# A gated convolution block on eight cores: the first seven steps and the tail written out in another order

## The chip, the cores and the metric

The kernel runs on all 8 cores of one Trainium2 chip. Each core computes one half of the frequency rows of one of four batch entries, and no core waits for another. The metric is the device time of the slowest core in microseconds (us). A core has five engines that run side by side, each in the order of its own program: TensorE (PE, matrix products), VectorE (DVE), ScalarE (ACT), GpSimd (POOL), and SyncE (SP), which only starts DMA transfers here. They are tied together by semaphores.

## The reference

Input x has the shape (4, 128, 128, 512): batch, channels C, rows F, time T; H is 256.

```python
y = x * rsqrt(mean(x**2, axis=1) + 1e-6) * g_norm
ab = einsum('oc,bcft->boft', w_in, y) + b_in
a, b = ab[:, :H], ab[:, H:]
y = a * sigmoid(b)
y = conv_general_dilated(y, w_dw, padding=[(1, 1), (2, 0)], feature_group_count=H) + b_dw
y = silu(y)
out = x + einsum('co,boft->bcft', w_out, y) + b_out
```

## The kernel before, in words

A core has 64 output rows, worked on in 32 pairs of rows (PAIRS); the front part, which makes the gated rows that the convolution reads, has 33 (FRONTS, m = 0 to 32), since a row of margin is needed. Half the 256 gated channels (h = 0) are convolved on TensorE as a blocked product, the other half (h = 1) on VectorE, tap by tap.

The work on a pair m goes through these helpers, named in the code:

- SP `load(m)` brings x. ACT `square(m)`, PE `sum_squares(m)` and ACT or DVE `mean_squares(m)` give the mean squares as a row `ms_row`. SP `gather_ms(m)` turns it over the partitions, POOL `inverse_rms(m)` makes 1/rms of it, SP `send_rinv(m)` puts that into DRAM and `spread_rinv(m)` brings it back copied to all partitions (512 KB).
- `normalise(m)` multiplies x by it (DVE up to m = 2, POOL from 3 on). Every operand of TensorE is split in a high and a low part: ACT `xn_high`, `block_high`, `s1_high`, `z0_high` and POOL (for the first pairs DVE) `xn_low`, `block_low`, `s1_low`, `z0_low`. A product is then three passes.
- PE `project_b(m, h, r)` and `project_a(m, h)` are the first projection; ACT `tanh` and `half_up` make the sigmoid of b, DVE `gate0(m)` and `gate1(m)` multiply by it. The two parities of PSUM bank mean that a `project_b` waits for an earlier `tanh`.
- h = 0: SP `move_y(m)` (4 transfers) brings the gated rows to blocks, PE `conv(u)` convolves them (two to a pair, 36 matmuls each), ACT `silu_block(u)` adds the bias and the silu, SP `move_z(m, half)` (4 transfers) brings them back. `block_hi` and `block_lo` are the convolution's weights, built at the start in three parts (`build_high`, `build_low`); `conv(0)` waits for all of them.
- h = 1: ACT `first_tap(m)` and DVE `tap(m, 0..7)` are the convolution, each waiting for the one before it; ACT `silu_taps(m)` follows.
- PE `project_s1`, `project_z0` are the second projection, DVE `add_residual(m, r)` adds bias and x, SP `store(m, r)` writes a row.

What sets the order around the change: every engine's order is written out by hand as a list of such calls. Steps 8 to 29 stand in a loop `for s in range(8, 30)` on each engine, with one pair a turn. The calls ahead of the loop (the first seven steps) and behind it (the tail) are single lines. SP's list matters too: a transfer whose semaphore is not there yet holds back all that stand behind it. A call's waits stand in its own helper: for instance gather_ms(m) waits for mean_squares(m), and spread_rinv(m) for send_rinv(m), by these lines:

```python
                sp.wait_ge(ms_read, m - DIRECT + 1)
                sp.wait_ge(rinv_out[m % 2], 16 * moves(m))
```

The semaphores are the same whatever the order, so a call that is put early waits for its producer, and holds up its engine.

## Time and profile before

| | |
|---|---|
| time, median of 3 runs | 507.33 us (505.8 to 509.05) |
| profiled execution | 508.1 us, its slowest core's span 506.3 us |
| spans of the other cores | 502.3 to 505.1 us |
| PE, DVE | 475.8 us and 471.5 us busy, 94% and 93% |
| ACT, POOL | 437.8 us and 413.6 us busy, 86% and 82% |
| DMA | 85.61 MB, mean 169 GB/s |

The times in the rows count from the span's start on the slowest core. In timelines and in the chain a row has its start, its duration, the engine, the kernel's line and what it writes and reads; the bracket at the end says how long the engine was idle before it, and for whom it waited. The span is the time from the first to the last instruction.

### The profile page before, as it was taken

How to read it: one execution, taken by the hardware profiler on the slowest of the kernel's cores; microseconds unless marked ns; L12 is line 12 of the kernel's file. 1: busy time of each engine (PE TensorE's matmuls, PEld its weight loads, DVE VectorE, ACT ScalarE, POOL GpSimd, SP SyncE). 2: the span in 40 equal slices, each digit the busy share in tenths (PEclk: the TensorE clock that was granted, in tenths of full speed). 3: DMA queues.
4: the chain of work that ended last, by engine and by line, in shares of the span. 5: the costliest groups of instructions: out<-in, count | busy, mean ns of one | idle time of the engine just before them, and what ended most of it. 6: DMA issues, size and time to landing. Idle time of an engine off the chain costs nothing.

```text
span 506.3 us, 10477 instructions; the slowest of 8 cores (502.3 to 506.3 us)
## 1 busy us (share of the span) xinstructions
PE 475.8 (94%) x3738; PEld 360.5 (71%) x3738; DVE 471.5 (93%) x472; ACT 437.8 (86%) x587; POOL 413.6 (82%) x204
## 2 busy tenths in 40 slices
PE   3876898999999999999999998999999999999886
PEld 3344676777877777777877776778777777778672
DVE  4679998999999999999999998999999999989996
ACT  3488997999999999999999989999999999977741
POOL 2528788879999999999999979999999998975550
PEclk9999999999999999999999999999999999999999
DMA  8255465566578667767787786657667666544445
GB/s 223 75 168 139 125 164 127 170 144 188 172 210 192 180 195 191 173 193 167 193 208 163 191 174 171 192 165 195 166 210 192 192 175 187 138 128 119 96 107 205
DMA packets 66959, 85.61 MB, mean 169 GB/s; under 512 B 16860, under 2 KB 50396, under 8 KB 66908
## 3 DMA queue, kind: packets, MB, share of 16 engines
q1 hardware_dynamic: 66300, 84.31, 62.1%
q10 hardware_dynamic: 608, 0.64, 0.5%
q8 instruction: 30, 0.49, 0.4%
q14 instruction: 21, 0.17, 0.2%
HBM read 33.80 MB, written 16.90 MB: 100 GB/s over the span
## 4 chain that ended last, share of the span: by engine, by line
PE 79%; DMA 6%; POOL 5%; ACT 4%; issue 3%; SPq 2%; DVE 1%; POOLq 0%; ACTq 0%
PE p_c L1248 27%; PE p_b L1166 16%; PE p_a L1166 15%; PE p_o L1292 8%; PE p_o L1277 8%; PE p_c L1179 3%; DMA xr<-x 2%; POOL yb_lo L460 2%; DMA ms_sb<-ms_row 1%; DMA z<-rinv_dram 1%; POOL xn L445 1%; ACT zb L609 1%; ACT sig L573 1%; SPq L295 1%; PE p_tap L1196 1%
## 5 line engine op out<-in xcount | busy, mean ns | idle before, releaser
L987 DVE SCALAR_TENSOR_TENSOR p_tap<-y,par,p_tap 128x1024 f32<-128x1024 f32 (+1 forms) x244 | 290.4, 1198 | 9.5 <-ACT p_tap L620 4.9
L1248 PE MATMUL p_c<-yb_hi,block_lo 64*128 64x256 f32 x744 | 111.8, 295 | 4.0 <-POOL yb_lo L460 4.0
L1248 PE MATMUL p_c<-yb_hi,block_hi 64*128 64x256 f32 x744 | 105.6, 278 | 0.0
L1248 PE MATMUL p_c<-yb_lo,block_hi 64*128 64x256 f32 x744 | 105.5, 278 | 0.0
L573 ACT ACTIVATE sig<-p_b,bin_half 128x512 f32<-128x512 f32 x123 | 84.0, 683 | 11.2 <-PE p_b L1166 9.0
L1248 PEld LDWEIGHTS p_c<-yb_hi,block_lo 64*128 64x128 f32 x744 | 70.8, 185 | 26.6 <-issue 21.0
L460 POOL TENSOR_TENSOR yb_lo<-yb,yb_hi 128x1024 fp32r<-128x1024 f32 x32 | 70.5, 2202 | 16.8 <-ACT yb_hi L589 16.5
L476 POOL TENSOR_TENSOR z_lo<-z,z_hi 128x1024 fp32r<-128x1024 f32 x30 | 72.0, 2398 | 12.4 <-ACT z_hi L657 12.4
L468 POOL TENSOR_TENSOR s_lo<-s,s_hi 128x1024 fp32r<-128x1024 f32 x30 | 72.3, 2409 | 11.8 <-ACT s_hi L640 11.8
L445 POOL TENSOR_TENSOR xn<-xr,rinv_b 128x1024 f32<-128x1024 f32 x29 | 70.0, 2412 | 8.4 <-DMA rinv_b<-rinv_dram 8.0
L581 ACT ACTIVATE sig<-sig,half 128x1024 f32<-128x1024 f32 (+1 forms) x66 | 75.1, 1138 | 0.3
L437 POOL TENSOR_TENSOR rinv<-ms_sb,neg_half 128x8 f32<-128x8 f32 (+1 forms) x33 | 55.3, 1676 | 20.0 <-DMA ms_sb<-ms_row 12.1
L1248 PEld LDWEIGHTS p_c<-yb_lo,block_hi 64*128 64x128 f32 x744 | 71.2, 185 | 0.0
L1248 PEld LDWEIGHTS p_c<-yb_hi,block_hi 64*128 64x128 f32 x744 | 71.1, 185 | 0.0
L452 POOL TENSOR_TENSOR xn_lo<-xn,xn_hi 128x1024 fp32r<-128x1024 f32 x29 | 70.0, 2413 | 1.4 <-ACT xn_hi L563 1.4
L609 ACT ACTIVATE zb<-p_c,par 128x256 f32<-128x256 f32 x124 | 51.5, 467 | 11.0 <-PE p_c L1248 9.9
L1166 PE MATMUL p_b<-xn_hi,win_lo 128*128 128x512 f32 x123 | 51.9, 422 | 6.6 <-ACT sig L573 3.6
L1166 PE MATMUL p_a<-xn_hi,win_lo 128*128 128x512 f32 x130 | 54.0, 415 | 4.0 <-DVE y L954 3.1
L1166 PE MATMUL p_a<-xn_lo,win_hi 128*128 128x512 f32 x130 | 50.9, 392 | 0.0
L1166 PE MATMUL p_a<-xn_hi,win_hi 128*128 128x512 f32 x130 | 50.8, 391 | 0.0
L969 DVE SCALAR_TENSOR_TENSOR y<-p_a,par,sig 128x512 f32<-128x512 f32 x65 | 45.7, 746 | 3.2 <-PE p_a L1166 2.7
L620 ACT ACTIVATE p_tap<-y,par 128x1024 f32<-128x1024 f32 (+1 forms) x42 | 37.7, 913 | 12.6 <-DVE z L987 11.3
(125 smaller groups left out, 932.8 us busy)
## 6 DMA issues: line engine op xcount, KB each, us to landing
yb<-y SPq DMA_DIRECT2D x132, 128.0 KB, 4.3
xr<-x SPq DMA_DIRECT2D x32, 512.0 KB, 5.3
out<-xr SPq DMA_DIRECT2D x64, 256.0 KB, 2.8
rinv_b<-rinv_dram SPq DMA_DIRECT2D x30, 512.0 KB, 5.7
z<-zb SPq DMA_DIRECT2D x240, 64.0 KB, 2.5
y<-zb SPq DMA_DIRECT2D x12, 64.0 KB, 2.3
z<-rinv_dram SPq DMA_DIRECT2D x1, 512.0 KB, 6.5
ms_sb<-ms_row SPq DMA_DIRECT2D x31, 4.0 KB
```

The lines of the kernel that those rows point to most:

```text
L437: nc.gpsimd.tensor_tensor(rinv[:, m % 2, begin:], ms_sb[:, m % 2, begin:], neg_half[:, begin:], ALU.pow).then_inc(rinv_ready, 1)
L445: nc.gpsimd.tensor_tensor(xn[:, :], front(m), factor(m), ALU.mult).then_inc(xn_ready, 1)
L452: nc.gpsimd.tensor_tensor(xn_lo[:, m % 2, :], xn[:, :], xn_hi[:, m % 2, :].bitcast(fp32), ALU.subtract).then_inc(xn_lo_ready, 1)
L460: nc.gpsimd.tensor_tensor(yb_lo[:, s, :, 1:1 + TB], yb[:, :, :], yb_hi[:, s, :, 1:1 + TB].bitcast(fp32), ALU.subtract).then_inc(yb_lo_read ...
L468: nc.gpsimd.tensor_tensor(s1_lo[:, m % 2, :, :, :], s1[:, m % 2, :, :, :], s1_hi[:, m % 2, :, :, :].bitcast(fp32), ALU.subtract).then_inc( ...
L476: nc.gpsimd.tensor_tensor(z0_lo[:, :, :], z0[:, m % 2, :, :], z0_hi[:, :, :].bitcast(fp32), ALU.subtract).then_inc(z0_lo_ready, 1)
L573: nc.scalar.activation(sig[:, h, r, :], b_bank(n), ACT.Tanh, bias=bin_half[:, HB + h:HB + h + 1], scale=0.5).then_inc(tanh_ready, 1)
L581: nc.scalar.activation(s, s, ACT.Identity, bias=half[:, 0:1], scale=0.5).then_inc(sig_ready, 1)
L609: nc.scalar.activation(zb[:, 2 * g // G, t, g % (G // 2), :], conv_bank(u, t), ACT.Silu, bias=bblk[:, t * G + g:t * G + g + 1]).then_inc(z ...
L987: last = nc.vector.scalar_tensor_tensor(out=after[:, r:r + n, :], in0=y1[:, at:at + n, kw:kw + T], scalar=wdw[:, kh * KW + kw:kh * KW + kw ...
L1166: ins = nc.tensor.matmul(psum, w, v, start=i == 0, stop=i == len(todo) - 1)
L1248: last = nc.tensor.matmul(conv_bank(u, t), w[rows, g, dp, dj, :], v[rows, (QUAD * k + dp) % BLOCK_SLOTS, g, dj:dj + TB], start=i == 0, sto ...
```

## The change

In the list of each of the five engines, the calls ahead of the loop and those behind it are put in another order. No call is added or left out, and no call goes into or out of the loop or to another engine. Helpers, buffers and semaphores are the same. The diff is long; this is its core.

```diff
@@ -309,62 +309,62 @@
             load(3)
             load(5)
             gather_ms(2)
+            gather_ms(3)
             send_rinv(2)
-            gather_ms(3)
             spread_rinv(2)
+            send_rinv(3)
             move_y(0)
             gather_ms(4)
-            send_rinv(3)
+            spread_rinv(3)
             load(6)
-            spread_rinv(3)
-            gather_ms(5)
             send_rinv(4)
             move_y(1)
             spread_rinv(4)
+            load(7)
+            gather_ms(5)
+            load_wout()
             move_y(2)
             send_rinv(5)
-            load(7)
-            load_wout()
+            load(9)
             spread_rinv(5)
             move_y(3)
             gather_ms(6)
             load(8)
             send_rinv(6)
             spread_rinv(6)
+            move_y(4)
+            gather_ms(7)
             move_z(0, 0)
-            load(9)
-            gather_ms(7)
-            move_y(4)
             move_z(1, 0)
+            move_z(0, 1)
             send_rinv(7)
-            move_z(0, 1)
+            move_y(5)
+            move_z(1, 1)
             spread_rinv(7)
-            move_y(5)
+            store(0, 0)
             gather_ms(8)
-            move_z(1, 1)
-            store(0, 0)
+            move_z(2, 0)
+            load(10)
             send_rinv(8)
+            move_y(6)
+            gather_ms(9)
             spread_rinv(8)
-            load(10)
-            move_z(2, 0)
-            gather_ms(9)
-            move_y(6)
+            store(0, 1)
...
@@ -376,28 +376,28 @@
                 spread_rinv(s + 3)
                 move_y(s + 1)
             move_z(PAIRS - 5, 0)
-            store(PAIRS - 7, 0)
-            store(PAIRS - 8, 1)
             move_z(PAIRS - 6, 1)
+            move_y(PAIRS - 1)
             move_z(PAIRS - 5, 1)
-            move_y(PAIRS - 1)
-            store(PAIRS - 6, 0)
             move_z(PAIRS - 4, 0)
             move_y(PAIRS)
             move_z(PAIRS - 3, 0)
-            store(PAIRS - 5, 0)
+            store(PAIRS - 7, 1)
+            store(PAIRS - 7, 0)
...
@@ -482,44 +482,44 @@
                                         ).then_inc(blocks_lo_ready, 1)
             inverse_rms(0)
+            build_low(0)
             inverse_rms(1)
             inverse_rms(2)
-            build_low(0)
+            build_low(1)
             inverse_rms(3)
             inverse_rms(4)
             normalise(3)
             block_low(1)
+            normalise(4)
             inverse_rms(5)
-            normalise(4)
-            build_low(1)
+            xn_low(4)
             block_low(2)
-            xn_low(4)
             normalise(5)
...
@@ -669,25 +669,25 @@
             square(4)
             tanh(0, 0, 1)
             xn_high(1)
+            tanh(0, 1, 1)
             half_up(0, 0)
+            half_up(0, 1)
             square(5)
-            tanh(0, 1, 1)
             tanh(1, 0, 0)
-            half_up(0, 1)
             tanh(1, 0, 1)
+            tanh(1, 1, 0)
             half_up(1, 0)
+            tanh(1, 1, 1)
             xn_high(2)
+            block_high(0)
+            half_up(1, 1)
+            tanh(2, 0, 0)
+            first_tap(0)
+            tanh(2, 0, 1)
+            xn_high(3)
             mean_squares(5)
-            block_high(0)
-            tanh(1, 1, 0)
-            tanh(1, 1, 1)
-            half_up(1, 1)
-            first_tap(0)
-            tanh(2, 0, 0)
-            tanh(2, 0, 1)
             half_up(2, 0)
             block_high(1)
-            xn_high(3)
             tanh(2, 1, 0)
             tanh(2, 1, 1)
             half_up(2, 1)
@@ -695,84 +695,84 @@
             square(6)
             tanh(3, 0, 1)
             half_up(3, 0)
+            xn_high(4)
+            tanh(3, 1, 0)
+            tanh(3, 1, 1)
             block_high(2)
-            tanh(3, 1, 0)
-            xn_high(4)
-            tanh(3, 1, 1)
             first_tap(1)
+            tanh(4, 0, 0)
+            silu_taps(0)
+            s1_high(0)
+            tanh(4, 0, 1)
             half_up(3, 1)
             silu_block(0)
-            tanh(4, 0, 0)
             mean_squares(6)
+            half_up(4, 0)
             square(7)
-            silu_taps(0)
             block_high(3)
-            tanh(4, 0, 1)
             silu_block(1)
-            half_up(4, 0)
-            s1_high(0)
             xn_high(5)
-            silu_block(2)
             tanh(4, 1, 0)
             first_tap(2)
...
@@ -792,51 +792,51 @@
...
-            tanh(PAIRS, 1, 1)
-            half_up(PAIRS, 1)
+            first_tap(PAIRS - 2)
             block_high(PAIRS)
-            first_tap(PAIRS - 2)
-            s1_high(PAIRS - 4)
+            z0_high(PAIRS - 4)
             silu_taps(PAIRS - 3)
+            s1_high(PAIRS - 3)
             silu_block(UNITS_OF_CONV - 4)
-            s1_high(PAIRS - 3)
-            z0_high(PAIRS - 4)
             silu_block(UNITS_OF_CONV - 3)
             first_tap(PAIRS - 1)
             silu_block(UNITS_OF_CONV - 2)
             z0_high(PAIRS - 3)
             silu_block(UNITS_OF_CONV - 1)
+            silu_taps(PAIRS - 2)
             move_z(PAIRS - 1, 1)
-            silu_taps(PAIRS - 2)
             silu_taps(PAIRS - 1)
         @blk.vector
@@ -1000,35 +1000,34 @@
                 nc.vector.scalar_tensor_tensor(out=row, in0=out_bank(n), scalar=bout_sb[:, 0:1], in1=row,
                                                op0=ALU.add, op1=ALU.add).then_inc(o_ready, 1)
-            direct_mean(0)
             split_blocks()
             prepare_weights()
+            build_low(2)
+            direct_mean(0)
             build_high(0)
             direct_diagonals(0)
             direct_mean(1)
             mean_squares(2)
-            build_low(2)
             direct_diagonals(1)
             normalise(0)
+            mean_squares(3)
             xn_low(0)
-            mean_squares(3)
             normalise(1)
-            mean_squares(4)
             xn_low(1)
             gate0(0)
             gate1(0)
+            build_high(1)
+            mean_squares(4)
             normalise(2)
-            build_high(1)
             gate0(1)
+            xn_low(2)
             block_low(0)
-            xn_low(2)
             gate1(1)
-            build_high(2)
             tap(0, 0)
             tap(0, 1)
+            xn_low(3)
+            tap(0, 2)
             gate0(2)
...
@@ -1037,58 +1036,59 @@
             tap(0, 7)
             gate0(3)
             tap(1, 0)
+            build_high(2)
             tap(1, 1)
             tap(1, 2)
+            prepare_wout()
             tap(1, 3)
-            prepare_wout()
+            gate1(3)
             tap(1, 4)
             tap(1, 5)
-            gate1(3)
             tap(1, 6)
...
@@ -1112,32 +1112,32 @@
             tap(PAIRS - 4, 3)
+            gate0(PAIRS - 1)
             tap(PAIRS - 4, 4)
-            gate0(PAIRS - 1)
             tap(PAIRS - 4, 5)
-            add_residual(PAIRS - 7, 1)
             tap(PAIRS - 4, 6)
             tap(PAIRS - 4, 7)
+            add_residual(PAIRS - 7, 1)
...
@@ -1297,86 +1297,86 @@
             direct_sums(0)
             direct_sums(1)
             sum_squares(2)
+            direct_spread(0)
             sum_squares(3)
-            direct_spread(0)
             direct_spread(1)
             project_b(0, 0, 1)
+            project_b(0, 1, 1)
             sum_squares(4)
             project_a(0, 0)
-            project_b(0, 1, 1)
             project_b(1, 0, 0)
             project_b(1, 0, 1)
             project_a(0, 1)
             project_b(1, 1, 0)
-            sum_squares(5)
             project_b(1, 1, 1)
             project_a(1, 0)
             project_a(1, 1)
             project_b(2, 0, 0)
             project_b(2, 0, 1)
+            project_a(2, 0)
+            sum_squares(5)
             project_b(2, 1, 0)
-            project_a(2, 0)
             project_b(2, 1, 1)
+            project_b(3, 0, 0)
             project_a(2, 1)
-            project_b(3, 0, 0)
             project_b(3, 0, 1)
             project_b(3, 1, 0)
             project_b(3, 1, 1)
             project_a(3, 0)
+            project_b(4, 0, 0)
+            project_a(3, 1)
+            project_b(4, 0, 1)
             conv(0)
-            project_b(4, 0, 0)
+            project_b(4, 1, 0)
             sum_squares(6)
-            project_b(4, 0, 1)
             conv(1)
-            project_a(3, 1)
-            project_b(4, 1, 0)
+            project_a(4, 0)
             conv(2)
-            project_a(4, 0)
             project_b(4, 1, 1)
+            project_a(4, 1)
             sum_squares(7)
             project_b(5, 0, 0)
-            project_a(4, 1)
+            project_b(5, 0, 1)
             conv(3)
-            project_b(5, 0, 1)
-            project_s1(0, 0)
+            project_b(5, 1, 0)
             project_a(5, 0)
-            project_b(5, 1, 0)
-            project_a(5, 1)
             project_b(5, 1, 1)
             conv(4)
             project_b(6, 0, 0)
+            project_a(5, 1)
             sum_squares(8)
+            project_s1(0, 0)
             project_b(6, 0, 1)
             project_z0(0, 0)
             conv(5)
             project_s1(0, 1)
+            project_b(6, 1, 0)
+            project_a(6, 0)
...
@@ -1395,43 +1395,43 @@
                 project_b(s + 1, 1, 1)
             conv(UNITS_OF_CONV - 10)
             project_z0(PAIRS - 8, 1)
+            project_a(PAIRS - 2, 1)
             project_b(PAIRS - 1, 0, 0)
-            project_a(PAIRS - 2, 1)
+            project_s1(PAIRS - 7, 0)
             project_b(PAIRS - 1, 0, 1)
             conv(UNITS_OF_CONV - 9)
-            project_b(PAIRS - 1, 1, 0)
-            project_s1(PAIRS - 7, 0)
             project_z0(PAIRS - 7, 0)
-            project_b(PAIRS - 1, 1, 1)
             project_a(PAIRS - 1, 0)
             project_s1(PAIRS - 7, 1)
+            project_b(PAIRS - 1, 1, 0)
             conv(UNITS_OF_CONV - 8)
+            project_z0(PAIRS - 7, 1)
+            project_b(PAIRS - 1, 1, 1)
+            project_a(PAIRS - 1, 1)
+            conv(UNITS_OF_CONV - 7)
             project_b(PAIRS, 0, 0)
-            project_z0(PAIRS - 7, 1)
...
```

Three places show what stands in a row now. The first is SP, at the first transfers after the loads. `ms_sb<-ms_row` is gather_ms, `rinv_dram<-rinv` send_rinv, `rinv_b<-rinv_dram` and `z<-rinv_dram` are spread_rinv(2) and spread_rinv(3), `yb<-y` is move_y(0). Before, from gather_ms(3) on:

```order
L252 DMA ms_sb<-ms_row 128x1x8
L271 DMA rinv_b<-rinv_dram 128x1024
L283 DMA yb<-y 32x4x256 x4
L252 DMA ms_sb<-ms_row 128x1x8
L262 DMA rinv_dram<-rinv 128x8
L240 DMA xr<-x 128x1024
L271 DMA z<-rinv_dram 128x1024
```

Of the change, from gather_ms(2) and (3) on:

```order
L252 DMA ms_sb<-ms_row 128x1x8 x2
L262 DMA rinv_dram<-rinv 128x8
L271 DMA rinv_b<-rinv_dram 128x1024
L262 DMA rinv_dram<-rinv 128x8
L283 DMA yb<-y 32x4x256 x4
L252 DMA ms_sb<-ms_row 128x1x8
L271 DMA z<-rinv_dram 128x1024
```

send_rinv(3) went ahead of move_y(0) and gather_ms(4); spread_rinv(3) stays behind both.

The second is DVE around the first taps: `block_hi` is build_high, `xn_lo` xn_low, L954 gate0, L969 gate1, L987 a tap (the last of a pair writes `z`). Before, from gate1(1) on:

```order
L969 SCALAR_TENSOR_TENSOR y<-p_a,par,sig 128x2x256 x2
L884 TENSOR_TENSOR block_hi<-eye,wblk_hi 128x4x256
L987 SCALAR_TENSOR_TENSOR p_tap<-y,par,p_tap 128x1024 x2
L954 SCALAR_TENSOR_TENSOR y<-p_a,par,sig 128x1024
L987 SCALAR_TENSOR_TENSOR p_tap<-y,par,p_tap 128x1024
L907 TENSOR_TENSOR xn_lo<-xn,xn_hi 128x1024
L987 SCALAR_TENSOR_TENSOR p_tap<-y,par,p_tap 128x1024 x3
```

Of the change, from the same gate1(1) on:

```order
L969 SCALAR_TENSOR_TENSOR y<-p_a,par,sig 128x2x256 x2
L987 SCALAR_TENSOR_TENSOR p_tap<-y,par,p_tap 128x1024 x2
L907 TENSOR_TENSOR xn_lo<-xn,xn_hi 128x1024
L987 SCALAR_TENSOR_TENSOR p_tap<-y,par,p_tap 128x1024
L954 SCALAR_TENSOR_TENSOR y<-p_a,par,sig 128x1024
L987 SCALAR_TENSOR_TENSOR p_tap<-y,par,p_tap 128x1024 x3
L969 SCALAR_TENSOR_TENSOR y<-p_a,par,sig 128x2x256 x2
L987 SCALAR_TENSOR_TENSOR p_tap<-y,par,p_tap 128x1024
L987 SCALAR_TENSOR_TENSOR z<-y,par,p_tap 128x1024
L954 SCALAR_TENSOR_TENSOR y<-p_a,par,sig 128x1024
L987 SCALAR_TENSOR_TENSOR p_tap<-y,par,p_tap 128x1024
L884 TENSOR_TENSOR block_hi<-eye,wblk_hi 128x4x256
```

xn_low(3) went ahead of tap(0, 2) and gate0(2), and build_high(2) from before the first tap to behind tap(1, 0).

The third is ACT behind the loop: L573 is a tanh, L620 first_tap(28), L581 half_up(31, 0), L609 silu_block(55), L589 block_high(30), L563 xn_high(32). Before, from tanh(31, 0, 1) on:

```order
L573 ACTIVATE sig<-p_b,bin_half 128x512
L620 ACTIVATE p_tap<-y,par 128x1024
L581 ACTIVATE sig<-sig,half 128x1024
L573 ACTIVATE sig<-p_b,bin_half 128x512
L609 ACTIVATE zb<-p_c,par 128x256 x2
L589 ACTIVATE yb_hi<-yb 128x4x256
L563 ACTIVATE xn_hi<-xn 128x1024
```

Of the change, from tanh(31, 0, 0) on:

```order
L573 ACTIVATE sig<-p_b,bin_half 128x512
L620 ACTIVATE p_tap<-y,par 128x1024
L573 ACTIVATE sig<-p_b,bin_half 128x512
L589 ACTIVATE yb_hi<-yb 128x4x256
L563 ACTIVATE xn_hi<-xn 128x1024
L609 ACTIVATE zb<-p_c,par 128x256 x2
L581 ACTIVATE sig<-sig,half 128x1024
```

first_tap(28) went ahead of tanh(31, 0, 1), and block_high(30) ahead of silu_block(55), half_up(31, 0) and tanh(31, 1, 0).

## Rows read from the trace of the kernel before

**Rows 1.** The page's head and its busy time of two engines.
```profile
span 506.3 us, 10477 instructions; the slowest of 8 cores (502.3 to 506.3 us)
...
PE 475.8 (94%) x3738; PEld 360.5 (71%) x3738; DVE 471.5 (93%) x472; ACT 437.8 (86%) x587; POOL 413.6 (82%) x204
```
**Rows 2.** Busy time of each engine in stretches; the first figure is the length.
```profile
core 6: us, PE busy (x) PEld busy (x) DVE busy (x) ACT busy (x) POOL busy (x), PEclk, DMA share, GB/s
0.00:25.00 25.00, 15.92 (x64) 9.39 (x65) 14.42 (x27) 10.04 (x13) 10.41 (x23) 1.00 0.55 151
25.00:50.00 25.00, 18.05 (x74) 11.65 (x74) 22.33 (x21) 21.02 (x28) 13.72 (x7) 1.00 0.52 146
50.00:90.00 40.00, 36.05 (x317) 27.09 (x316) 36.34 (x37) 35.49 (x50) 34.38 (x16) 1.00 0.57 145
90.00:121.00 31.00, 31.00 (x244) 23.99 (x242) 28.93 (x29) 28.54 (x40) 25.01 (x13) 1.00 0.63 164
121.00:436.00 315.00, 313.06 (x2552) 241.65 (x2553) 306.30 (x301) 299.90 (x404) 292.99 (x133) 1.00 0.69 183
436.00:506.30 70.30, 61.66 (x493) 46.69 (x491) 63.16 (x62) 42.81 (x58) 37.12 (x16) 0.97 0.48 136
```
**Rows 3.** The chain that ended last, its end: start, duration, what.
```profile
498.39 1.29 DVE z L987
...
499.70 1.24 ACT s L631
```
**Rows 4.** Waits of DVE, 441 to 500 us: total, times, longest.
```profile
DVE xr L1000 <- PE p_o L1292: 0.8, 3, 0.4
DVE xr L1000 <- PE p_b L1292: 0.6, 1, 0.6
DVE p_tap L987 <- ACT p_tap L620: 0.6, 1, 0.6
DVE y L969 <- PE p_a L1166: 0.5, 1, 0.5
```
**Rows 5.** Timeline of SP: move_y(0), gather_ms(4), spread_rinv(3).
```profile
25.41 2.54 SPq L283 DMA_DIRECT2D yb<-y  x4
28.05 0.58 SPq L252 DMA_DIRECT2D ms_sb<-ms_row  x1
...
30.26 0.32 SPq L271 DMA_DIRECT2D z<-rinv_dram  x1
```
**Rows 6.** Timeline of POOL: normalise(3), block_low(1), block_low(2).
```profile
36.83 2.41 POOL L445 TENSOR_TENSOR xn<-xr,z 128x1024 f32<-128x1024 f32 x1 [4.92 <-DMA z<-rinv_dram]
40.69 2.19 POOL L460 TENSOR_TENSOR yb_lo<-yb,yb_hi 128x1024 fp32r<-128x1024 f32 x1 [1.44 <-ACT yb_hi L589]
...
49.64 2.19 POOL L460 TENSOR_TENSOR yb_lo<-yb,yb_hi 128x1024 fp32r<-128x1024 f32 x1
```
**Rows 7.** Timeline of DVE: xn_low(1), gate1(0), normalise(2), xn_low(3).
```profile
23.49 1.23 DVE L907 TENSOR_TENSOR xn_lo<-xn,xn_hi 128x1024 fp32r<-128x1024 f32 x1 [0.65 <-ACT xn_hi L563]
...
27.41 0.76 DVE L969 SCALAR_TENSOR_TENSOR y<-p_a,par,sig 128x512 f32<-128x512 f32 x1 [2.02 <-PE p_a L1166]
28.07 1.22 DVE L901 TENSOR_TENSOR xn<-xr,rinv_b 128x1024 f32<-128x1024 f32 x1
...
41.79 2.16 DVE L907 TENSOR_TENSOR xn_lo<-xn,xn_hi 128x1024 fp32r<-128x1024 f32 x1
```
**Rows 8.** Timeline of ACT: xn_high(3).
```profile
40.51 1.04 ACT L563 ACTIVATE xn_hi<-xn 128x1024 fp32r<-128x1024 f32 x1
```
**Rows 9.** Timeline of PE: the first matmuls of conv(0).
```profile
52.09 0.39 PE L1248 MATMUL p_c<-yb_hi,block_lo 64*128 64x256 f32 x2 [1.20 <-POOL yb_lo L460]
```
**Rows 10.** Timeline of PE: the first matmuls of conv(56).
```profile
450.58 0.39 PE L1248 MATMUL p_c<-yb_hi,block_lo 64*128 64x256 f32 x2 [0.57 <-POOL yb_lo L460]
```
**Rows 11.** Timeline of SP: spread_rinv(7), then move_z(1,1).
```profile
78.89 0.52 SPq L271 DMA_DIRECT2D rinv_b<-rinv_dram  x1
...
85.03 2.53 SPq L295 DMA_DIRECT2D z<-zb  x4
```

223 lines of the change are left out of this document (111 added, 112 removed).

## The prediction

> **What bounds the kernel now.** I read the page first, then busy time by stretches, then the chain, then single rows of each engine in the stretches whose order changes. The page has TensorE busy for 475.8 us and VectorE for 471.5 us of a 506.3 us span [rows 1]. The two engines are nearly tied, so a new order can only take away idle time of both. The stretches say where it is [rows 2]. From 121 to 436 us, the loop that the change does not touch, PE is busy for 313.1 of 315 us and DVE for 306.3: PE sets the pace and DVE has about 8.7 us of slack. Ahead of 90 us PE idles for 9.1 + 7.0 + 4.0 = 20.0 us, of which some ten are the first load and cannot go. From 90 to 121 us PE does not idle at all. From 436 us on PE idles for 8.6 us, but the chain of the last microseconds leaves through DVE and ends in the silu of the last pair, its projection, residual and store, from 499.70 on [rows 3]. So the start is worth what PE idles before 90 us, and the end what DVE idles between 441 and 500 us: 0.8 + 0.6 + 0.6 + 0.5 = 2.5 us by its waits [rows 4].
>
> **The sum is made against the profiled execution**, 508.1 us (span 506.3 and 1.8 around it), which is 0.8 above the median of the three runs, 507.33. No instruction is added or removed; every term is a wait that goes or comes. The working is the same throughout: I take the new order, give each instruction its duration from a row, and start it when its engine is free and its producers are done.
>
> **Start, first stop: the row of 1/rms for pair 3.** Before, SP sends move_y(0) at 25.41, gather_ms(4) at 28.05, and spread_rinv(3) at 30.26, whose data let POOL begin normalise(3) at 36.83 [rows 5, 6]. Now send_rinv(3) stands ahead of move_y(0), which looks like 4 us gained. But spread_rinv(3) now stands behind gather_ms(4), and that waits for mean_squares(4) on DVE, which moved from before gate0(0) to behind gate1(0) and build_high(1). gate1(0) starts at 27.41 [rows 7] and its producers are not earlier; 0.76 for it, 1.22 for build_high (the duration of the same size at 28.07) and 0.4 for the means, less the small overlaps, is 29.6; the gather issues for 0.58 [rows 5], so spread_rinv(3) goes out at 30.2. That is where it was. The term is 0. normalise(2), which started at 28.07, moves to 29.6, but xn_low(2) is put ahead of block_low(0), so TensorE gets pair 2 about 1.4 us earlier.
>
> **Second stop: 36 to 58 us.** DVE is full here, so its order counts. build_high(2) (1.2 us) leaves the place before the first tap and goes behind tap(1,0). xn_low(3) goes two places up; it needs normalise(3), done at 36.83 + 2.41 = 39.24, and 1.04 of ScalarE's xn_high [rows 8], so it starts at 40.35 after 1.4 us of idle DVE. Before, it started at 41.79 and took 2.16, where the same shape took 1.23 at 23.49 [rows 7]: it began inside POOL's block_low(1), 40.69 to 42.88, and ended 1.07 after that [rows 6]. Now POOL stands idle then, so I take 1.23. With 2.16 everything behind it would be 0.9 later. The Trainium skill (SBUF — State Buffer, "SBUF: two separate sides") says that VectorE with two SBUF inputs and GpSimd hold a shared port pair exclusively, and the second one blocks; by that rule the 1.23 is right for a gap, and the sum is as I make it. The trace's 1.07 behind the end of POOL's work agrees. DVE thus reaches gate1(2) at 47.7 as before, but still owes build_high(2).
>
> On ScalarE, xn_high(3) is put ahead of half_up(2,0), block_high(1) and the rest, so those come 2 to 3 us later. gate0(2) goes 3.3 us later, block_low(1) from 40.69 to 42.75, send_rinv(5) 3.5 us later, block_low(2) from 49.64 to 51.65 [rows 6]. conv(0) waits last for build_high(2): behind tap(1,0) it ends at 55.3, so conv(0) starts at 55.4 in place of 52.09 [rows 9]. This is covered: project_b(4,0,0), project_a(3,1) and project_b(4,0,1) now stand ahead of conv(0) and fill the time. Counted by work done, PE is 0.3 us ahead at 57.8.
>
> **Third stop: 58 to 121 us.** Two groups of projections now wait for ScalarE: project_b(5,0,1) for tanh(5,0,0) (0.8 us) and project_b(5,1,1) for tanh(5,1,0), which stands behind xn_high(6) (1.2 us). conv(1) waits for mean_squares(6), now behind silu_block(0) (0.6). Against this, the waits of before in this stretch, which are most of the 4.0 us that PE idles from 50 to 90 us [rows 2], shrink. My walk has conv(5) end 0.9 us later than before, and conv(9) with equal work done 1.0 us later, with DVE 1.5 us later at the loop's entry, which its slack takes in. **Term of the start: +1.0 us**; over some sixty steps I hold it to 2 us, so from -1.0 to +3.0. PE has no slack in the loop, so this carries through to 436 us.
>
> **End.** conv(56) waited 0.57 us for yb_lo of POOL at 450.58 [rows 10], since block_high(30) stood behind tanh(31,1,0) and silu_block(55). Now block_high(30) follows tanh(31,0,1): yb_lo is done at 448.1, and conv(56) starts at 448.7 with one projection (0.85) less done, a gain of about 1.0. first_tap(28) goes ahead, so tap(28,0) loses its 0.6 wait for ScalarE [rows 4]; gate1(31) ends 1.4 us earlier, gate0(32) 1.85, tap(30,7) 2.0. Of this 0.25 is given back at add_residual(29,0) and (29,1), which wait for p_o and p_b of pair 29 as before. The last tap ends at 497.9 in place of about 499.7. What follows it [rows 3] is the same. **Term of the end: -1.75 us.** It cannot exceed the 2.5 of [rows 4]; it is 0 if one of the moved feeders (z0_high(28), now behind the z move that lands at about 474.5, or block_low(32)) comes 2 us later than I have it.
>
> **Sum:** 508.1 + 1.0 - 1.75 = 507.35 against the profiled 508.1, that is 0.75 less; from the median 507.33, **506.6 us**.
>
> **Rivals.**
> *A, a late 1/rms row near pair 7 makes the start dearer, and the kernel is slower.* SP issued spread_rinv(7) at 78.89 and move_z(1,1) after it at 85.03 [rows 11]. Now move_y(5) and move_z(1,1), eight transfers of 2.54 and 2.53 us of issue in all, stand between send_rinv(7) and spread_rinv(7), which goes out at 85.5. normalise(7) then starts at 91.6, and xn_low(7) ends at 98.0, just when project_b(7,0,0) wants it. In the profile such a row took about 5.3 to 7 us to land. At 7 PE waits 1 to 1.5 us here, and again for pair 8. It decides once the landing takes over 5.8 us. For it: the new places are plain in the order. Against: before, xn_low(7) was ready well ahead. Price +2 to +3 on the sum: 509.2.
> *B, the start gains.* xn_low(2) and xn_low(3) come earlier, and PE idles 7.0 us from 25 to 50 us; if ScalarE's later half_up costs less than I have it, the start is -1 and not +1: 504.6. Against: project_a(2,1) then waits for gate0(2).
> *C, both ends are swallowed.* The end's gain is lost on ScalarE, the start is +1: 508.3.
> *D, over 1% slower.* Several rows of 1/rms late in the loop itself, 5 us or more. Against: from pair 10 on my walk has spread_rinv ahead of its old time.
>
> **How the numbers follow.** The forecast, 505.5 to 508, has a chance of 0.4; A 0.22, B 0.17, C 0.13, D 0.04, and 0.04 for a start that gains 5 us or more. 506.6 is the likeliest. The range: the low end is B with the end's bound, 507.33 - 1.0 - 2.5 = 503.8, and the high end A with no gain at the end, 507.33 + 3.0 = 510.3; a measured median moves by about 1 us, so 503.3 to 510.5. A measurement of this kernel tells about 1% (5 us) from no change. No case but D and its mirror crosses that: faster 0.05, same 0.89, slower 0.06.
>
> **What would show it.** Right: PE idles between 7 and 90 us as much as before or 1 us more; conv(0) starts near 55.4 and stands behind build_high(2); spread_rinv(3) goes out near 30.2; the loop's period is unchanged; DVE's waits from loop's end to the last tap shrink from 2.5 to about 1 us. Wrong: spread_rinv(3) at 26, or conv(0) before 52, or PE idle at pair 7 or 8, or a loop with waits of its own.

## The result, and the profile after

The changed kernel takes 513.15 us (median of 6 runs, 511.35 to 514.53) against 506.57 before (6 runs, 504.93 to 509.05): ratio 1.0125, 95% interval 1.009 to 1.016. It is 6.6 us slower, where 506.6 us was forecast and 510.5 was the top of the range. The profiled execution took 514.02 us; its slowest core is core 7. Here are its head and busy time, and its stretches, as in [rows 1] and [rows 2].

```profile
span 512.2 us, 10477 instructions; the slowest of 8 cores (507.3 to 512.2 us)
...
PE 475.6 (93%) x3738; PEld 360.1 (70%) x3738; DVE 474.1 (93%) x472; ACT 437.6 (85%) x587; POOL 413.6 (81%) x204
```
```profile
core 7: us, PE busy (x) PEld busy (x) DVE busy (x) ACT busy (x) POOL busy (x), PEclk, DMA share, GB/s
0.00:25.00 25.00, 14.64 (x60) 8.64 (x60) 13.32 (x24) 8.00 (x10) 13.79 (x24) 1.00 0.49 146
25.00:50.00 25.00, 17.58 (x78) 11.84 (x74) 20.90 (x21) 21.37 (x28) 10.04 (x6) 1.00 0.53 159
50.00:90.00 40.00, 32.33 (x273) 23.39 (x273) 39.03 (x35) 31.64 (x44) 25.59 (x13) 1.00 0.42 113
90.00:121.00 31.00, 30.00 (x264) 23.08 (x262) 25.70 (x27) 27.82 (x40) 27.19 (x13) 1.00 0.64 145
121.00:436.00 315.00, 312.94 (x2520) 241.22 (x2519) 304.51 (x299) 298.62 (x402) 291.99 (x133) 0.99 0.63 186
436.00:512.20 76.20, 68.11 (x553) 51.92 (x551) 70.68 (x70) 50.19 (x68) 44.94 (x20) 1.00 0.48 136
```

TensorE's busy time is what it was. It idles 3.7 us more between 50 and 90 us (32.33 busy in place of 36.05), and there VectorE is busy for 39.03 of 40 us with 35 instructions, where it had 36.34 us with 37: it has become the engine that sets the pace, and some of its instructions have grown longer. The last stretch is longer because all of it comes later.

The time is that of the slowest of eight cores, so I placed three marks in every core: the start of conv(10), where the loop is entered, the start of conv(52), and the end of the last instruction. The medians over the eight cores, in us:

| | conv(10) starts | from there to conv(52) | from there to the end | the end |
|---|---|---|---|---|
| before | 121.1 | 299.05 | 83.1 | 504.8 |
| changed | 126.45 | 300.0 | 81.8 | 508.4 |
| difference | +5.35 | +0.95 | -1.3 | +3.6 |

Each column is a median of its own, so the differences do not add up to the last. By the mean of the eight cores they do: +5.0, +0.8 and -1.3, together +4.5.

In the slowest cores, 6 before and 7 after, conv(10) goes from 121.16 to 127.48, and the loop from 301.1 to 302.95. (Before, cores 6 and 7 lose 2 us in one turn of the loop, near 306 us, behind a wait of TensorE of 1.2 and 1.4 us for a tanh; why is not known.) **The loss is made ahead of the loop, some more at its entry, and the tail gives 1.3 us back.**

Four places stand out. First, GpSimd and ScalarE near 40 us, then the matmul of project_b(3,0,0) behind them (timelines; in brackets the idle time before and what ended it):

```profile
38.23 2.38 POOL L445 TENSOR_TENSOR xn<-xr,z 128x1024 f32<-128x1024 f32 x1 [3.26 <-DMA z<-rinv_dram]
44.13 2.21 POOL L460 TENSOR_TENSOR yb_lo<-yb,yb_hi 128x1024 fp32r<-128x1024 f32 x1 [3.52 <-ACT yb_hi L589]
```
```profile
40.64 1.06 ACT L563 ACTIVATE xn_hi<-xn 128x1024 fp32r<-128x1024 f32 x1 [2.12 <-POOL xn L445]
41.61 0.46 ACT L597 ACTIVATE ms_row<-p_c,eps 128x256 f32<-128x256 f32 x1
41.97 1.14 ACT L581 ACTIVATE sig<-sig,half 128x1024 f32<-128x1024 f32 x1
43.01 1.04 ACT L589 ACTIVATE yb_hi<-yb 128x1024 fp32r<-128x1024 f32 x1
43.95 0.68 ACT L573 ACTIVATE sig<-p_b,bin_half 128x512 f32<-128x512 f32 x1
```
```profile
44.77 0.47 PE L1166 MATMUL p_b<-xn_hi,win_lo 128*128 128x512 f32 x1 [3.50 <-ACT sig L573]
...
56.73 0.39 PE L1248 MATMUL p_c<-yb_hi,block_lo 64*128 64x256 f32 x2
```

ScalarE stands 2.12 us at xn_high(3), waiting for normalise(3), with mean_squares(5), half_up(2,0), block_high(1) and tanh(2,1,0) behind it; TensorE idles 3.50 us for that tanh. Over the eight cores this wait is 1.8 to 3.5 us. Before, project_b(3,0,0) waits 0.6 to 1.6 us, for xn_low(3), behind 0.8 us at project_a(2,1), which stood ahead of it. conv(0) starts at 56.73.

Second, prepare_wout on VectorE and what GpSimd does beside it:

```profile
59.11 0.89 DVE L871 CAST wout_hi<-wout 128x256 fp32r<-128x256 f32 x1
60.04 2.48 DVE L872 TENSOR_TENSOR wout_lo<-wout,wout_hi 128x256 fp32r<-128x256 f32 x1
```
```profile
57.45 2.41 POOL L445 TENSOR_TENSOR xn<-xr,rinv_b 128x1024 f32<-128x1024 f32 x1 [2.16 <-DMA rinv_b<-rinv_dram]
59.82 2.42 POOL L468 TENSOR_TENSOR s_lo<-s,s_hi 128x1024 fp32r<-128x1024 f32 x1
```

The call takes 3.4 us: its first half began beside normalise(5), and its second half ends as s1_low(0) does. Over the eight cores it takes 2.8 to 3.5 us. In the kernel before the same two rows were these:

```profile
58.05 0.29 DVE L871 CAST wout_hi<-wout 128x256 fp32r<-128x256 f32 x1
58.37 0.43 DVE L872 TENSOR_TENSOR wout_lo<-wout,wout_hi 128x256 fp32r<-128x256 f32 x1
```

Third, load(11) on SyncE (125.32) and square(11) on ScalarE, in the changed kernel, with TensorE behind it; then the same two of before, where nothing waits:

```profile
124.89 0.33 SPq L262 DMA_DIRECT2D rinv_dram<-rinv  x1
125.32 0.38 SPq L240 DMA_DIRECT2D xr<-x  x1
...
130.62 1.06 ACT L554 ACTIVATE xsq<-xr 128x1024 f32<-128x1024 f32 x1 [1.73 <-DMA xr<-x]
...
134.09 0.64 PE L1179 MATMUL p_c<-xsq,ones 128*32 128x256 f32 x8 [1.31 <-ACT zb L609]
```
```profile
115.50 0.37 SPq L240 DMA_DIRECT2D xr<-x  x1
...
121.50 1.06 ACT L554 ACTIVATE xsq<-xr 128x1024 f32<-128x1024 f32 x1
```

Fourth, the granted clock from 30 to 62 us. Two cores of the changed kernel, 0 and then 7, columns as above:

```profile
30.00:62.00 32.00, 25.44 (x120) 17.56 (x118) 29.09 (x28) 25.45 (x32) 19.61 (x9) 0.84 0.53 157
```
```profile
30.00:62.00 32.00, 22.89 (x135) 15.60 (x135) 29.97 (x27) 27.56 (x34) 19.28 (x9) 1.00 0.56 161
```

Five of eight cores (0, 2, 3, 5, 6) have 0.84 here, one of eight (0.89) before. TensorE is busy for longer in core 0 than in core 7, yet does fewer matmul rows, 120 against 135; the full-clock cores of before do 152 to 166. Yet the five are not later than the other three at the loop: their conv(10) starts at 126.0 to 127.0 us, that of cores 1, 4 and 7 at 125.6 to 127.5, though prepare_wout took 0.4 to 0.7 us longer in these three.

### The profile page after: what moved, and what is told of

Read it like the earlier page. It is cut to its first block, busy times and chain, and to the rows that moved or that the text cites. A ratio compares the mean times of both kernels' runs of the same rounds, so it can differ in the third digit from the quotient of the medians.

```text
span 512.2 us, 10477 instructions; the slowest of 8 cores (507.3 to 512.2 us)
## 1 busy us (share of the span) xinstructions
PE 475.6 (93%) x3738; PEld 360.1 (70%) x3738; DVE 474.1 (93%) x472; ACT 437.6 (85%) x587; POOL 413.6 (81%) x204
## 4 chain that ended last, share of the span: by engine, by line
PE 65%; DVE 15%; DMA 5%; POOL 5%; issue 4%; SPq 2%; ACT 2%; ACTq 0%; DVEq 0%; POOLq 0%
PE p_c L1248 21%; PE p_a L1166 13%; PE p_b L1166 13%; DVE p_tap L987 9%; PE p_o L1277 7%; PE p_o L1292 7%; PE p_c L1179 3%; DMA s<-w_in_t 2%; SPq L295 1%; POOL xn L445 1%; DVE xr L1000 1%; DVE y L969 1%; DMA z<-rinv_dram 1%; POOL s_lo L468 1%; DMA rinv_b<-rinv_dram 1%
## 5 line engine op out<-in xcount | busy, mean ns | idle before, releaser
L987 DVE SCALAR_TENSOR_TENSOR p_tap<-y,par,p_tap 128x1024 f32<-128x1024 f32 (+1 forms) x244 | 290.6, 1198 | 7.0 <-ACT p_tap L620 2.3
L573 ACT ACTIVATE sig<-p_b,bin_half 128x512 f32<-128x512 f32 x123 | 84.2, 685 | 7.0 <-PE p_b L1166 4.1
L437 POOL TENSOR_TENSOR rinv<-ms_sb,neg_half 128x8 f32<-128x8 f32 (+1 forms) x33 | 54.9, 1664 | 25.4 <-DMA ms_sb<-ms_row 16.7
L581 ACT ACTIVATE sig<-sig,half 128x1024 f32<-128x1024 f32 (+1 forms) x66 | 75.2, 1142 | 0.1
L609 ACT ACTIVATE zb<-p_c,par 128x256 f32<-128x256 f32 x124 | 51.7, 469 | 6.0 <-PE p_c L1248 5.1
L620 ACT ACTIVATE p_tap<-y,par 128x1024 f32<-128x1024 f32 (+1 forms) x42 | 37.8, 915 | 16.8 <-DVE z L987 16.7
L1000 DVE SCALAR_TENSOR_TENSOR xr<-p_o,par,xr 128x512 f32<-128x512 f32 x59 | 44.1, 748 | 7.3 <-PE p_o L1292 6.7
```

What stands on the lines that cost most here:

```text
L437: nc.gpsimd.tensor_tensor(rinv[:, m % 2, begin:], ms_sb[:, m % 2, begin:], neg_half[:, begin:], ALU.pow).then_inc(rinv_ready, 1)
L573: nc.scalar.activation(sig[:, h, r, :], b_bank(n), ACT.Tanh, bias=bin_half[:, HB + h:HB + h + 1], scale=0.5).then_inc(tanh_ready, 1)
L581: nc.scalar.activation(s, s, ACT.Identity, bias=half[:, 0:1], scale=0.5).then_inc(sig_ready, 1)
L609: nc.scalar.activation(zb[:, 2 * g // G, t, g % (G // 2), :], conv_bank(u, t), ACT.Silu, bias=bblk[:, t * G + g:t * G + g + 1]).then_inc(z ...
L987: last = nc.vector.scalar_tensor_tensor(out=after[:, r:r + n, :], in0=y1[:, at:at + n, kw:kw + T], scalar=wdw[:, kh * KW + kw:kh * KW + kw ...
```

## The experiments

Ratios are to the kernel before, run on the same chip, with 95% intervals. Marks are of one profiled execution of each kernel: four kernels whose order is that of before up to 115 us have their median conv(10) at 120.5 to 121.8 us, so a difference of under 1.3 us in that mark tells nothing. A core is "at half clock" if its TensorE was at 1.2 GHz for some time between 30 and 62 us.

**The two halves apart.** One kernel has the new start on every engine with the old tail, the other the old start with the new tail.

> The new order of the first seven steps on all five engines, with the tail of before. Theory 'start': all of the loss is made ahead of the loop (conv(10) 6.3 us later) and the tail gives 2.3 us back, so without the new tail the kernel is slower than the changed one: conv(10) at 127.5, the end at about 506.6 + 8.2 = 514.8 us. Rival 'tail does nothing of its own': the 2.3 us were only the slack that a late tail has anyway; then this kernel ends where the changed one does, 513.2 us. Rival 'start is worth only the walked +1.0 us': 507.6 us.

Measured 1.0171 (1.0128 to 1.0214). conv(52) to the end is 83.1 us, as before, in the median core.

> The start of before with the new order from step 30 on. Theory 'start': the tail gains 2.3 us by itself: tap(28,0) and conv(56) wait for nothing, 504.3 us. Rival 'tail does nothing of its own': 506.6 us. In both conv(10) is where it was before, at 121.2.

Measured 0.9985 (0.9962 to 1.0008); the same stretch is 81.8. The start makes the whole loss, and the tail's gain is its own: 1.3 us in both pairs of kernels, not 2.3. The 2.3 was the difference of the slowest cores, 84.05 us in core 6 of before and 81.8 in core 7 of the change; the missing 1.0 goes with a fall of the clock at 491.7 us in core 6 of before, not with the order.

**Setup put back.**

```diff
+            direct_mean(0)
             split_blocks()
             prepare_weights()
-            build_low(2)
-            direct_mean(0)
             build_high(0)
...
             mean_squares(2)
+            build_low(2)
```

> The changed kernel with the setup calls in the old order: on VectorE direct_mean(0) first and build_low(2) behind mean_squares(2), on GpSimd build_low(0) behind inverse_rms(2), on TensorE direct_spread(0) behind sum_squares(3). Theory 'blocked pairs' (a VectorE and a GpSimd call that ran beside each other and stretched: inverse_rms(0), direct_diagonals(0) here, prepare_wout later): the 2.0 us that gate0(0) is late go, conv(0) starts at about 55.4 in place of 56.7, and as VectorE is full from there on 1.3 to 2.0 us of it reach the end: 511.2 to 511.9 us. Rival 'walk' (the loss is build_high(2) in front of conv(0) and the order of ScalarE and TensorE behind it): conv(0) still waits for build_high(2), the gain is taken up there and the end moves by under 0.5 us: 512.7 to 513.2 us.

Measured 1.0146 (1.0102 to 1.019): no gain. gate0(0) starts at 25.3 to 26.1 in place of 25.4 to 26.9, but normalise(3), which waits for the transfer, starts at 36.6 to 38.5 (35.8 to 38.2 in the changed kernel). What came earlier waits there: TensorE's wait ahead of project_b(3,0,0) grows to 3.2 to 4.3 us and all eight cores are at half clock. The setup was not the cause.

**prepare_wout moved two places ahead.**

```diff
             build_high(2)
+            prepare_wout()
             tap(1, 1)
             tap(1, 2)
-            prepare_wout()
```

> The changed kernel with prepare_wout moved two places ahead on VectorE, from behind tap(1,2) to behind build_high(2), where GpSimd runs nothing from 55.3 to 57.5. Theory 'blocked pairs': it takes 0.75 us again in place of 3.4, VectorE's chain to the loop gains 2.65 us: conv(10) at 124.8 and 510.5 us. Rival 'walk': VectorE is waited for elsewhere and the 2.65 us turn into waits: 512.5 to 513.2 us. Rival 'clock' (the lower granted clock of 25 to 90 us on some cores is what costs): no change, 513.2 us.

Measured 1.0136 (1.0094 to 1.0179). The place was badly chosen. In five cores the call takes 0.75 us; in cores 2 and 4 it fell beside normalise(5) and then s1_low(0) and took 5.0 us, in core 6 2.9. In cores 2 and 4 conv(10) starts at 129.1 and 130.4, against 122.1 in core 3, the best. The slowest core decides, so the time said nothing, and the cores one by one said a lot.

**load(11) ahead of send_rinv(10) again.**

```diff
+            load(11)
             send_rinv(10)
-            load(11)
```

> The changed kernel with load(11) put back ahead of send_rinv(10) in SyncE's queue, where it doesn't stand behind the wait for inverse_rms(10). Theory 'late load': in the changed kernel square(11) waits up to 2.2 us for load(11) and the cores in which it does lose 1.5 to 3.9 us between conv(10) and conv(52); that loss goes in all eight cores (298.9 to 299.2 us between the two in each), and as the cores that lost most are the ones that end last, the time falls by 1.5 to 2 us: 511.2 to 511.7 us. Rival 'loop loss has another source' (a low clock at 133 to 137 us, a late gather): the loss stays, 513.2 us.

Measured 1.012 (1.0103 to 1.0137). square(11) waits 0.3 us at most (2.2 before the edit), and conv(10) to conv(52) is 299.1 us in the median core in place of 300.0, though one core still loses 2 us. The gain expected in the time did not show by itself.

**prepare_wout and s1_low(0) back.**

```diff
+            tap(1, 3)
             prepare_wout()
-            tap(1, 3)
...
-            s1_low(0)
             inverse_rms(6)
             block_low(3)
             xn_low(5)
+            s1_low(0)
```

> The changed kernel with prepare_wout behind tap(1,3) and s1_low(0) behind xn_low(5), both as before, so that VectorE's two copies run beside inverse_rms(6) or nothing. Theory 'blocked pairs': they take 0.75 us on every core (3.4 in the changed kernel, 0.75 or 5.0 in the one with prepare_wout behind build_high(2)), conv(10) 1.5 to 2.7 us earlier on the median core (at 123.7 to 125), the time 511.2 us where the late load(11) still costs what it did. Rival 'waits take it': VectorE then waits for project_a(4,0) and (4,1), conv(10) under 0.7 us earlier, 513 us.

Measured 1.009 (1.0065 to 1.0114). The call takes 0.75 us on every core, the median conv(10) goes from 126.45 to 124.2. That is 2.3 us at this mark, more than its scatter. In time the ratio is 1.009 against the 1.0125 of the changed kernel, and the two intervals overlap.

**Three parts back together.** The edit is the sum of three above: the setup, prepare_wout with s1_low(0), and load(11).

> The changed kernel with the three parts put back together: the setup calls, prepare_wout and s1_low(0), load(11). Theory 'three places': conv(10) at 122 to 124 on the median core, 298.9 to 299.2 us from conv(10) to conv(52) in all of them, 508.5 us (the walked late build_high(2) and the order of ScalarE are left, about +2). Rival 'clock': the stretches at half clock between 33 and 58 us that five of eight cores of the changed kernel have come from the order that is left, and hold the slowest core back: 511 us or more.

Measured 1.0069 (1.0052 to 1.0085). No core loses more than 0.9 us in the loop. Median conv(10) is 124.7, so the setup and load(11) gave nothing more at this mark. The time lies between the theory and its rival, and the rival's cause is seen in the cores: cores 0 and 7 keep the full clock and have conv(10) at 122.3 and 121.4, like before; the six at half clock have it at 123.0 to 126.5.

**Single calls moved in the kernel before.** One place later for prepare_wout, then two places, then load(11) behind send_rinv(10).

```diff
-            prepare_wout()
             tap(1, 4)
+            prepare_wout()
```

> The kernel before with one call moved: prepare_wout one place later on VectorE, behind tap(1,4) in place of tap(1,3), so that it runs beside GpSimd's block_low(3) (60.3 to 62.5 us) in place of inverse_rms(6). Theory 'blocked pairs': its second copy ends only when block_low(3) does, 2.2 to 2.5 us in place of 0.75; VectorE then has 0.6 us of slack ahead of gate0(4), so conv(10) is 1 to 1.5 us later and the time 507.6 to 508.1 us. Rival 'the stretch came from something else': 0.75 us and 506.8 us.

Measured 1.0006 (0.9995 to 1.0018), and the call takes 0.75 us: I put it at 58.8 us, where it still ended ahead of GpSimd's block_low(3). A miss of the placement, that tells nothing of the pair.

```diff
-            prepare_wout()
             tap(1, 4)
             tap(1, 5)
+            prepare_wout()
```

> The kernel before with prepare_wout two places later, behind tap(1,5): one place later it still ended before GpSimd's block_low(3) began (60.3 us); here it starts at about 60.5, beside it. Theory 'blocked pairs': it ends with block_low(3), at 62.5, 2.0 us long in place of 0.75; 1.25 us on VectorE, of which 0.6 are slack ahead of gate0(4): conv(10) 0.6 to 1.2 us later, 507.0 us against 506.3. Rival 'not this pair': 0.75 us and no change. The time alone can hardly tell these apart; the length of the call does.

Measured 1.0026 (1.0013 to 1.0039). Core 4, VectorE and then GpSimd beside it:

```profile
60.69 1.69 DVE L871 CAST wout_hi<-wout 128x256 fp32r<-128x256 f32 x1
62.41 0.42 DVE L872 TENSOR_TENSOR wout_lo<-wout,wout_hi 128x256 fp32r<-128x256 f32 x1
```
```profile
60.03 2.20 POOL L460 TENSOR_TENSOR yb_lo<-yb,yb_hi 128x1024 fp32r<-128x1024 f32 x1
```

The cast ends 0.15 us after GpSimd's operation, and the call takes 2.1 to 2.6 us on the eight cores. The blocking is shown, and one edit in the kernel before costs 1.3 us (0.7 to 2.0 by the interval).

```diff
-            load(11)
             move_z(3, 1)
             send_rinv(10)
+            load(11)
```

> The kernel before with one call moved: load(11) behind send_rinv(10) in SyncE's queue, as in the changed kernel. Theory 'late load': it is issued 2.5 us later, at 118, and lands at 122 to 124; square(11), at 120.3 to 121.5 before, waits 1 to 2 us for it in most cores, conv(10) to conv(52) takes 300 to 301 us in place of 299.0, and the time is 507.3 to 508.3 us against 506.3. Rival 'the load is hidden': no wait at square(11), 506.3 us.

Measured 1.0075 (1.0054 to 1.0096), more than expected. Core 4:

```profile
118.20 0.38 SPq L240 DMA_DIRECT2D xr<-x  x1
...
124.75 1.06 ACT L554 ACTIVATE xsq<-xr 128x1024 f32<-128x1024 f32 x1 [3.95 <-DMA xr<-x]
```

square(11) waits 1.5 to 3.95 us on every core, and conv(10) to conv(52) takes 300.1 to 304.2 us. The two cores that wait longest, 0 and 4 (3.2 and 3.95 us), also have the clock fall at 129 and 130 us, behind the wait, and they are the two that need over 303 us. One call, moved two places down a queue, costs 3.8 us in the slowest core, and 1.5 us from conv(10) to conv(52) in the median one.

**What the first 42 us are worth.** First all five engines back; on VectorE the edit reads, at its end:

```diff
+            build_high(2)
             tap(0, 0)
             tap(0, 1)
-            xn_low(3)
-            tap(0, 2)
             gate0(2)
+            tap(0, 2)
+            xn_low(3)
```

> The changed kernel with every engine's calls of the first 42 us in the order of before (VectorE to tap(0,2), with build_high(2) ahead of tap(0,0); ScalarE to tanh(2,1,1); TensorE to project_a(2,1); GpSimd to build_low(1); SyncE to move_y(2)), and prepare_wout, s1_low(0) and load(11) put back too. Behind that the order of the change. Theory 'early order': what the kernel with three parts put back still loses (1.0069) is made before 42 us, above all by the 3.3 us in which TensorE waits for tanh(2,1,0) behind xn_high(3), and by build_high(2): both are gone, conv(0) at 52 to 53, conv(10) at 120.5 to 122 in all cores, at most a core or two with a stretch at half clock, 505.0 to 505.5 us. Rival 'middle order': the loss is made by the order from 42 to 120 us; conv(10) stays at 123 to 126 and the time at 508 us or more.

Measured 1.0003 (0.9986 to 1.0021), two cores at half clock, median conv(10) at 121.6. All that the kernel with three parts back still lost is in the order of the first 42 us; the new order behind that costs nothing, though conv(0) starts 3.5 us later than before (median 55.25 against 51.7).

Then three calls alone, on top of the three parts (sum_squares(5) too goes back behind project_b(1,1,0)):

```diff
             xn_high(2)
+            mean_squares(5)
...
-            xn_high(3)
-            mean_squares(5)
             half_up(2, 0)
             block_high(1)
+            xn_high(3)
             tanh(2, 1, 0)
```

> The kernel with three parts put back, and with three calls more as before: xn_high(3) behind block_high(1) and mean_squares(5) behind xn_high(2) on ScalarE, sum_squares(5) behind project_b(1,1,0) on TensorE. Theory 'ScalarE waits for normalise(3)': the 1.9 us in which ScalarE stands at xn_high(3) go, tanh(2,1,0) is 1.0 to 1.6 us earlier, TensorE's idle ahead of project_b(3,0,0) falls from 3.3 to about 2 us, block_low(1) starts 2 us earlier; fewer cores have a stretch at half clock between 42 and 58 us (6 of 8 with three parts put back), and the time is 507.5 to 508.5 us. Rival 'build_high(2) is what is left': conv(0) waits for it in every core as it did, and the time is unchanged, 509.0 to 509.7 us.

Measured 1.0148 (1.0111 to 1.0185): worse than without the three moves. xn_low(3) now fell beside block_low(1) and took 2.35 us, and at sum_squares(5), early again, TensorE stood 1.65 us for mean_squares(4), which VectorE's new order has later. Ahead of project_b(3,0,0) TensorE waited 4.0 to 5.5 us, all eight cores at half clock. My edit repaired one wait and opened another.

Next, with the first 42 us back, one call late again:

```diff
-            build_high(2)
             tap(0, 0)
...
             tap(1, 0)
+            build_high(2)
```

> The kernel with the first 42 us back (1.0003), and with the one call build_high(2) again where the change has it, behind tap(1,0) on VectorE. Theory 'covered': conv(0) waits for build_high(2) and starts 0 to 1 us later, but with the first 42 us back conv(0) was 3 us later than before already and conv(10) no later; VectorE's chain of taps sets conv(10), so 506.0 to 506.5 us. Rival 'walk': TensorE's late start at conv(0) is carried to the loop, conv(10) 1 to 2 us later, 507.5 us.

Measured 1.0015 (0.9997 to 1.0033), median conv(10) 1.1 us later, which is within the scatter of that mark: build_high(2) costs about 1 us at most.

Then, on top of the three parts, one engine's order up to 42 us at a time; of VectorE's edit this carries it:

```diff
-            build_high(1)
-            mean_squares(4)
             normalise(2)
+            build_high(1)
...
-            xn_low(3)
-            tap(0, 2)
             gate0(2)
+            tap(0, 2)
+            xn_low(3)
```

> The kernel with three parts put back (1.0069), and VectorE's calls up to tap(0,2) in the order of before, but build_high(2) still behind tap(1,0): normalise(2) comes ahead of build_high(1), and gate0(2) and tap(0,2) ahead of xn_low(3). Theory 'normalise(2)': it is 1.6 us earlier, so xn_low(2), gather_ms(4), send_rinv(3), normalise(3) are too, ScalarE no longer stands at xn_high(3) for 1.9 us, TensorE's idle ahead of project_b(3,0,0) falls below 2.5 us, at most 3 of 8 cores have a stretch at half clock in 30 to 60 us, 507.0 to 508.0 us. Rival 'ScalarE and TensorE': nothing, 509 us or more.

Measured 1.0101 (1.0072 to 1.013), median conv(10) at 126.65 in place of 124.7. normalise(3) did come earlier (35.4 to 36.1), but VectorE now ran gate0(2) and tap(0,2) ahead of xn_low(3), which then began inside block_low(1). Core 5, VectorE, GpSimd, TensorE:

```profile
43.32 1.80 DVE L907 TENSOR_TENSOR xn_lo<-xn,xn_hi 128x1024 fp32r<-128x1024 f32 x1
```
```profile
41.86 2.17 POOL L460 TENSOR_TENSOR yb_lo<-yb,yb_hi 128x1024 fp32r<-128x1024 f32 x1 [3.69 <-ACT yb_hi L589]
```
```profile
45.17 0.50 PE L1166 MATMUL p_b<-xn_hi,win_lo 128*128 128x512 f32 x1 [4.77 <-DVE xn_lo L907]
...
46.29 0.63 PE L1166 MATMUL p_a<-xn_hi,win_lo 128*128 128x512 f32 x1
46.71 0.63 PE L1166 MATMUL p_a<-xn_hi,win_hi 128*128 128x512 f32 x1
...
49.84 0.39 PE L1166 MATMUL p_b<-xn_hi,win_hi 128*128 128x512 f32 x1
```

After 4.77 us of idle TensorE the matmuls of one shape start every 0.42 us and take 0.63, where at 49.84 one takes 0.39: the granted clock is 1.2 GHz in between, and 2.4 behind it. All eight cores have it.

And ScalarE's and TensorE's, of which on ScalarE:

```diff
-            xn_high(3)
-            mean_squares(5)
             half_up(2, 0)
             block_high(1)
+            xn_high(3)
             tanh(2, 1, 0)
```

> The kernel with three parts put back (1.0069), and ScalarE's calls up to tanh(2,1,1) and TensorE's up to project_a(2,1) in the order of before; VectorE's stay as changed. Theory 'normalise(2)' (VectorE's order is what is left): no gain, 508.5 us or more, and as xn_low(3) comes with or behind block_high(1) it can fall beside GpSimd's block_low(1) and take over 2 us. Rival 'ScalarE and TensorE' (their order alone makes TensorE's wait of 3.3 us and the half clock behind it): 506.5 to 507.5 us with at most 3 of 8 cores at half clock in 30 to 60 us.

Measured 1.0174 (1.0126 to 1.0221), the worst. xn_low(3) takes 2.4 us beside block_low(1), all eight cores are at half clock, conv(10) starts at 129.2 to 131.3. This edit too has sum_squares(5) early, with 1.7 us of waiting for mean_squares(4), and TensorE then stands 5.4 to 6.3 us at project_a(2,1), for gate0(2). The old order of two engines against the new order of the others is worse than either order whole (1.0069 and 1.0003).

**The better version.** The old start with the new tail, once more:

> The start of before with the new tail once more, in five rounds, as it is the one version that came out below both kernels (0.9985, interval up to 1.0008). The trace showed 1.3 us from conv(52) to the end on six of eight cores and 0.2 to 0.5 on the two whose clock fell at 489 us. Theory 'the tail is worth 1.3 us': ratio 0.997 to 0.998 and an interval below 1. Rival 'the slowest core eats it': 0.999 to 1.0005.

Measured 0.9967 (0.995 to 0.9984); the first time it was 0.9985. It takes 504.8 us and beats both kernels, the one before (506.4 on this chip) by 1.6 us, where the trace shows 1.3.

## Why the prediction was wrong

**"Term of the start: +1.0 us" is the step that failed.** The median core lost 5.35 us there. The runs show two parts: prepare_wout beside GpSimd, 2.3 us at conv(10) when it alone is put back (126.45 to 124.2; 1.75 with the setup and load(11) back as well), and the order of the first 42 us, 3.1 us (124.7 with three parts back, 121.6 with those too). The 0.5 us that are left to 121.1 are within the scatter of the mark.

- *prepare_wout* had no term at all. The walk gave each instruction "its duration from a row", which leaves this call at the 0.75 us of before, although the second stop itself had read, from [rows 7] and [rows 6], that VectorE's xn_low(3) stretched beside GpSimd. The rule was applied to the one call that stopped being blocked, and not to the one that started to be. The Trainium skill (SBUF — State Buffer, "SBUF: two separate sides") says that of a VectorE operation with two SBUF inputs and a GpSimd one that reads SBUF the second to start is blocked until the first ends; the trace agrees, with the ends of the two 0.3 us apart (62.52 and 62.24).
- *First stop.* "spread_rinv(3) goes out at 30.2" was 32.07, since the walk took the setup as unmoved. Its term, 0, still held: normalise(3), which waits for that row, starts at 37.25 us in the median core of both kernels, and with the setup back the time did not fall.
- *Second stop.* xn_low(3) took 1.22 us as forecast, but from 41.74 and not from 40.35, and conv(0) stood behind build_high(2), at 56.7 and not 55.4; "this is covered" held to within 1 us (1.0015 against 1.0003). "Counted by work done, PE is 0.3 us ahead at 57.8" is wrong: from 30 to 62 us the profiled core does 135 matmul rows against 152. The wait for tanh(2,1,0) behind xn_high(3) was walked, as "2 to 3 us later", but not charged to TensorE, and the clock had no term. How the 3.1 us divide between the wait and the clock that falls is open. With three parts back, cores 0 and 7 waited 3.0 and 2.4 us, kept the full clock and are at 122.3 and 121.4, where cores 3 and 5 waited 3.3 and 2.7 us, fell, and are at 124.7 and 125.1; this speaks for the clock. In the changed kernel itself the cores that kept the clock are no earlier than those that fell. Holding the clock up with other matmuls was not tried.

**"PE has no slack in the loop, so this carries through" missed load(11).** The walk followed the 1/rms rows through SyncE's queue and not the loads. Put behind send_rinv(10), the load waits for inverse_rms(10). The loop lost 0.95 us in the median core, all of which came back with the load ahead again, and up to 3.9 in the slowest; in the kernel before the same move costs 3.8 us.

**"Term of the end: -1.75 us" was right in its mechanism and mis-sized.** The measured term is -1.3. Waits of VectorE behind 447 us fell from 2.5 us [rows 4] to this one row, where about 1 was forecast:

```profile
DVE xr L1000 <- PE p_o L1292: 0.8, 1, 0.8
```

The 2.5 us were too large a base for the term: [rows 4] are of core 6, whose clock fell at 491.7 us, and in cores 0, 1 and 7 of before, where it did not fall near there, the same waits come to 1.7 us. So 0.9 us of these waits went; what the rest of the 1.3 is was not looked for.

**The rivals.** A put its price on spread_rinv(7); project_b(7,0,0) waited 0.15 us, so its place is refuted. B, C and D did not occur as mechanisms: no row of 1/rms was late in the loop. The result lies on D's side, which had 0.04; the chance went wrong because each of the sixty steps was priced alone, with no case for a call that begins to stretch, or for TensorE's clock.

## What to carry to other kernels

When an order written by hand is changed, list for every moved VectorE call what GpSimd runs at its new time, and for every load what the instruction ahead of it in its queue waits for; both cost here far more than the calls moved. An order fits the other engines' orders: putting back the part of one or two engines made it worse three times (1.0148, 1.0101 and 1.0174, from 1.0069); in two of the three, sum_squares(5), early again, waited for a mean_squares(4) that VectorE still had late. Read all the cores, since the slowest decides, and two calls may meet in two cores of eight and miss each other in the rest.
